# First mixture of a fused kernel: one pass over all tokens against an early and a late part, with results stored per block and gathered per tile

**Trace summary.** The page is one execution under the profiler, slowest core; times in us unless marked ns, Lnnn a source line. Parts: engine busy times, 40 slices in busy tenths (PEclk is TensorE's granted clock), DMA queues, the critical chain, the costliest instruction groups (busy, mean ns, idle before and its releaser), DMA issues.

```text
span 794.1 us, 18584 instructions
## 1 busy us (share of the span) xinstructions
PE 609.9 (77%) x4431; PEld 520.6 (66%) x4432; DVE 469.8 (59%) x1677; ACT 439.4 (55%) x1590; POOL 386.3 (49%) x531
## 2 busy tenths in 40 slices
PE   2888861009999999906799997499999861999993
PEld 1567661009999999803344553399998851999993
DVE  4577855007777777859951346256777744455552
ACT  2566651008898998804462233459777620676762
POOL 4047777756788888866620000000333464466663
PEclk9855655559999999957899999589999875999998
DMA  5801112113333333265530012561233254333330
GB/s 216 259 29 55 55 52 83 53 49 83 91 98 87 91 91 88 64 196 175 191 94 0 24 47 74 139 216 63 76 124 127 78 200 140 105 107 103 100 93 9
DMA packets 71805, 79.94 MB, mean 101 GB/s; under 512 B 11844, under 2 KB 57800, under 8 KB 71492
## 3 DMA queue, kind: packets, MB, share of 16 engines
q1 hardware_dynamic: 61044, 55.95, 23.8%
q0 software_dynamic: 10704, 23.33, 8.5%
HBM read 43.36 MB, written 36.34 MB: 100 GB/s over the span
## 4 chain that ended last, share of the span: by engine, by line
PE 32%; DVE 8%; issue 5%; ACT 5%; DMA 3%; POOL 2%; SPq 1%; POOLq 0%; DVEq 0%; ACTq 0%
PE ps L1087 6%; PE ps L1103 5%; PE ps L1249 5%; ACT gram_dn L908 4%; PE ps L1174 2%; PE ps L1230 2%; PE ps L1276 2%; PE ps L1176 2%; PE ps L1208 1%; PE ps L1209 1%; POOL out L634 1%; DVE H L1630 1%; PE ps L1181 1%; DMA attention_xf<-HT_A 1%; DVE X L1610 1%
## 5 line engine op out<-in xcount | busy, mean ns | idle before, releaser
L1087 PE MATMUL ps<-xT,uT 128*128 128x128 f32 x1288 | 174.9, 280 | 0.4
L1087 PEld LDWEIGHTS ps<-xT,uT 128*128 128x128 f32 x1288 | 160.4, 196 | 2.8 <-issue 2.7
L630 POOL DMA_INDIRECT expert_results<-O,dest x105 | 106.0, 1009 | 33.4 <-issue 27.3
L1079 PE MATMUL ps<-ident,XB 128*128 128x128 f32 x161 | 45.2, 281 | 65.3 <-DMA XB<-expert_slots 65.3
L604 POOL DMA_INDIRECT expert_slots<-pads,pos x12 | 12.2, 1020 | 165.9 <-DVE pos L1444 154.8
L1549 DVE SCALAR_TENSOR_TENSOR hid<-ps,uT,gate 128x128 f32<-128x128 f32 x210 | 63.9, 346 | 48.5 <-ACT gate L777 47.6
L760 ACT ACTIVATE xT<-ps 128x128 f32<-128x128 f32 x161 | 45.5, 283 | 69.1 <-PE ps L1079 57.4
L908 ACT ACTIVATE gram_dn<-ps 128x128 f32<-128x128 f32 x256 | 66.3, 313 | 30.1 <-PE ps L1234 30.1
L783 ACT ACTIVATE hid<-ps,uT 128x128 f32<-128x128 f32 x224 | 63.8, 368 | 33.9 <-PE ps L1087 33.9
L593 POOL DMA_INDIRECT expert_slots<-travel,pos x56 | 54.1, 967 | 50.1 <-DVE pos L1444 33.3
L634 POOL DMA_INDIRECT out<-O,dest x56 | 55.8, 997 | 42.7 <-POOL dest L615 29.5
(11 more groups left out here) (276 smaller groups left out, 1313.0 us busy)
## 6 DMA issues: line engine op xcount, KB each, us to landing
XB<-expert_slots SPq DMA_DIRECT2D x56, 130.0 KB
XB<-expert_slots SPq DMA_DIRECT2D x105, 66.0 KB
travel<-expert_results SPq DMA_DIRECT2D x14, 448.0 KB, 4.5
tokens<-X SPq DMA_DIRECT2D x7, 448.0 KB, 5.4
travel<-attention_x SPq DMA_DIRECT2D x32, 98.0 KB
travel<-attention_xf SPq DMA_DIRECT2D x32, 98.0 KB
gu_y<-in_wtab SPq DMA_DIRECT2D x1, 3088.0 KB, 16.4
X<-in_x SPq DMA_DIRECT2D x1, 2688.0 KB, 8.9
```

The costliest lines, as they stand in the source:

```text
L630: po.indirect_dma_start(out=results, out_offset=bass.IndirectOffsetOnAxis(ap=dest[u][:, 0:1], axis=0), in_=O[u % OUT_SLOTS][:, :], in_offs ...
L1079: nc.tensor.transpose(ps[u % 2][:, 0:BLK], XB[u][:, 0:C], ident[:, :]).then_inc(s["T"], 1)
L1087: ins = mm(ps[2 + u % 4][:, c * BLK:(c + 1) * BLK], WB[u % W_SLOTS][:, c * P:(c + 1) * P], xT[u % 2][:, :], start=True, stop=True)
```

**Starting point.**

| what | value |
|---|---|
| median of 3 runs | 795.42 us (794.74 to 798.25) |
| the profiled execution | 795.96 us, span 794.1 us |
| mean granted TensorE clock | 0.847 |
| busy | PE 609.9 us (77%), VectorE 469.8 (59%), ScalarE 439.4 (55%), GpSimd 386.3 (49%) |

**Computes.**

```python
x = x + class_conv(ln_c(x))                      # 1x1 convolution by class weights
t = to_tokens(x)                                 # (6272, 128)
h = ln_t(t)
logits = h @ router_w + router_b
top_w, sel = top_k(logits, 2); top_w = softmax(top_w)
for e in range(8):                               # each token counts in its 2 experts only
    gate, up = split(h @ Wgu[e] + bgu[e], 2)     # 128 -> 256 + 256
    out = ((up + 1) * gate * sigmoid(1.702 * gate)) @ Wd[e] + bd[e]
    acc += out * tok_w[:, e]
x = from_tokens(t + acc)
x = x + conv_and_attention(ln_c(x))              # 1x1, dilated 3x3, two channel attentions
x = to_tokens(x); x = x + mixture_top1(ln_t(x))  # a second mixture, 8 experts, 1 per token
```

**Modification.** The seven groups are split in four early and three late ones. Each part has its own sorted buffer, counts and table: 63 blocks and 49 blocks, together 112 in place of 105. The table of the early part is made between the routing of groups 3 and 4; the experts start when both tables are made and the early sends have landed, and wait for the late sends only at the load of block 63. Results are no longer scattered: VectorE writes them to a ring of eight blocks, and SP stores four blocks at a time in block order. VectorE works out where each token's two results lie (`find_homes`), and GpSimd gathers them with one indirect DMA for each tile and expert choice, 98 in all: 56 once the early blocks are stored, 42 once all are. In the stage of 1x1 convolutions VectorE weighs and adds the results tile by tile and does the scaling that GpSimd did; ScalarE does the normalising that VectorE did.

```diff
@@ -44,9 +44,17 @@
-NBLK = tuple((k * T - E) // BLK + E for k in TOPK)
+EARLY = 4
+def blocks_for(rows):
+    return (rows - E) // BLK + E
+PART_BLKS = tuple(blocks_for(TOPK[0] * GW * n) for n in (EARLY, GROUPS - EARLY))
+NBLK = (sum(PART_BLKS), blocks_for(T))
...
@@ -111,7 +119,8 @@
-        results = dram("expert_results", (2 * T + PADS * BLK, C))
+        slots_of = (slots[0], dram("expert_slots_late", (E * REGION + JUNK * BLK, RW)))
+        results = dram("expert_results", (NBLK[0] * BLK, C))
...
@@ -185,7 +194,10 @@
-        YK = [[travel[:, (2 * u + k) * GW:(2 * u + k + 1) * GW] for k in range(2)] for u in range(2)]
+        in_travel = [travel[:, i * GW:(i + 1) * GW] for i in range(4)]
+        in_gram = [gram_dn[:, :, :, :].rearrange("p u m c -> p (u m c)")[:, i * GW:(i + 1) * GW] for i in range(4)]
+        YK = [in_gram[0:3:2], in_travel[0:2], in_travel[2:4], in_gram[1:4:2], in_travel[0:2], in_travel[2:4], in_gram[1:4:2]]
+        YK_FREE = (0, 0, 0, 0, 2, 3, 4)
...
@@ -422,60 +437,90 @@
-            def experts_load(r):
-                sp.wait_ge(R[r]["tot"], 2)
+            def fill_pads(r, part, out):
+                sp.wait_ge(R[r]["tot"], 2 * part + 2)
                 for e in range(E):
-                    n = sp.value_load(cnt_i[0:1, e:e + 1], min_val=0, max_val=T)
+                    n = sp.value_load(cnt_i[0:1, part, e:e + 1], min_val=0, max_val=T)
                     rows = pads[:, e, :] if r == 0 else pad1[:, :]
-                    sp.dma_start(slots[r][ds(n + e * REGION, BLK), :], rows).then_inc(R[r]["pads"], 16)
-                last = (GROUPS, BATCHES)[r]
-                for g in range(last - ROW_SLOTS, last):
-                    sp.wait_ge(s_scat[g % ROW_SLOTS], sent(r, g))
-                sp.wait_ge(R[r]["pads"], 16 * E)
-                sp.wait_ge(s_junk, 32)
-                sp.wait_ge(R[r]["tab"], 1)
+                    sp.dma_start(out[ds(n + e * REGION, BLK), :], rows).then_inc(R[r]["pads"], 16)
+            def load_block(r, q, u, source):
+                at = sp.value_load(tab_r[0:1, ds(UNR * q + u, 1)], min_val=0, max_val=E * REGION + (JUNK - 1) * BLK)
+                earlier = UNR * (q - 1) + u
+                if r == 1:
+                    wait_from(sp, R[r]["dest"], earlier + 1)
+                    wait_from(sp, R[r]["O"], earlier + 1)
+                sp.dma_start(XB[u][:, 0:(RW, RW1)[r]], source[ds(at, BLK), :]).then_inc(s_xb[u], 16)
+            def keep_results(q, h):
+                half = UNR // 2
+                sp.wait_ge(R[0]["O"], UNR * q + half * (h + 1))
+                sp.dma_start(results[ds((UNR * q + half * h) * BLK, half * BLK), :].rearrange("(i p) c -> p i c", p=BLK),
+                             O_ring[:, h * half * C:(h + 1) * half * C].rearrange("p (i c) -> p i c", c=C)
+                             ).then_inc(s_kept[h], 16)
+            def first_experts_load():
+                for part in range(2):
+                    fill_pads(0, part, slots_of[part])
+                sp.wait_ge(R[0]["tab"], 2)
+                sp.wait_ge(R[0]["pads"], 16 * 2 * E)
+                sp.wait_ge(s_junk, 48)
+                for g in range(EARLY):
+                    sp.wait_ge(s_scat[g % ROW_SLOTS], sent(0, g))
+                def body(q, last_early, source):
+                    for u in range(UNR):
+                        if u == last_early:
+                            source = slots_of[1]
+                            for g in range(EARLY, GROUPS):
+                                sp.wait_ge(s_scat[g % ROW_SLOTS], sent(0, g))
+                        load_block(0, q, u, source)
+                        if not (isinstance(q, int) and q == 0) and u in (0, UNR // 2):
+                            keep_results(q - 1, 2 * u // UNR)
+                turn, at = divmod(PART_BLKS[0], UNR)
+                body(0, None, slots_of[0])
+                with sp.Fori(1, turn) as q:
+                    body(q, None, slots_of[0])
+                body(turn, at, slots_of[0])
+                with sp.Fori(turn + 1, NBLK[0] // UNR) as q:
+                    body(q, None, slots_of[1])
+                for h in range(2):
+                    keep_results(NBLK[0] // UNR - 1, h)
+                for h in range(2):
+                    sp.wait_ge(s_kept[h], 16 * (NBLK[0] // UNR))
+            def second_experts_load():
+                fill_pads(1, 0, slots[1])
+                for g in range(BATCHES - ROW_SLOTS, BATCHES):
+                    sp.wait_ge(s_scat[g % ROW_SLOTS], sent(1, g))
+                sp.wait_ge(R[1]["pads"], 16 * E)
+                sp.wait_ge(R[1]["tab"], 1)
...
-            experts_load(0)
-            def load_y(g, u):
-                for k in range(2):
-                    if not isinstance(g, int) or g >= 2:
-                        sp.wait_ge(c_add, g - 1)
-                    src = results[k * T:(k + 1) * T, :].rearrange("(b n) c -> b (n c)", n=NPIX)
-                    loaded = s_y_first[k] if isinstance(g, int) and g == 0 else s_y[u]
-                    sp.dma_start(YK[u][k], src[:, ds(g * GW, GW)]).then_inc(loaded, 16)
+            first_experts_load()
...
@@ -586,12 +631,13 @@
                 for g in range(GROUPS):
                     t = g % ROW_SLOTS
+                    out = slots_of[g >= EARLY]
                             po.indirect_dma_start(
-                                out=slots[0], out_offset=bass.IndirectOffsetOnAxis(ap=pos[t][:, k, n:n + 1], axis=0),
+                                out=out, out_offset=bass.IndirectOffsetOnAxis(ap=pos[g][:, k, n:n + 1], axis=0),
                                 in_=TG0[t][k][:, n, :], in_offset=None).then_inc(s_scat[t], 16)
...
@@ -623,65 +670,47 @@
-                        if r == 0:
-                            po.indirect_dma_start(
-                                out=results, out_offset=bass.IndirectOffsetOnAxis(ap=dest[u][:, 0:1], axis=0),
-                                in_=O[u % OUT_SLOTS][:, :], in_offset=None).then_inc(s_sc[u], 16)
...
+                        po.indirect_dma_start(
+                            out=tokens_out, out_offset=bass.IndirectOffsetOnAxis(ap=dest[u][:, 0:1], axis=0),
+                            in_=O[u % OUT_SLOTS][:, :], in_offset=None, bounds_check=T - 1,
+                            oob_is_err=False).then_inc(s_sc[u], 16)
+                over_blocks(po, 1, body)
+            def gather_results(g):
+                part = int(g >= EARLY)
+                source = (results[0:PART_BLKS[0] * BLK, :], results)[part]
+                wait_from(po, c_add, YK_FREE[g])
+                for n in range(ROW):
+                    for k in range(2):
+                        tile = g * ROW + n
+                        po.indirect_dma_start(
+                            out=YK[g][k][:, n * C:(n + 1) * C], out_offset=None, in_=source,
+                            in_offset=bass.IndirectOffsetOnAxis(ap=home[:, k, tile:tile + 1], axis=0)
+                            ).then_inc(s_got[got_of[g][0]], 16)
             send_two_ways()
-            send_back(0)
-            po.wait_ge(R[0]["wb"], NBLK[0])
+            for g in range(GROUPS - ROW_SLOTS, GROUPS):
+                po.wait_ge(s_scat[g % ROW_SLOTS], sent(0, g))
+            po.wait_ge(R[0]["tab"], 2)
+            for h in range(2):
+                po.wait_ge(s_kept[h], 16 * -(-PART_BLKS[0] // UNR))
+            for g in range(EARLY):
+                gather_results(g)
+            for h in range(2):
+                po.wait_ge(s_kept[h], 16 * (NBLK[0] // UNR))
+            for g in range(EARLY, GROUPS):
+                gather_results(g)
             for k in range(2):
                 ins = po.memset(pairs[k].rearrange("p (y q b) -> p y q b", y=SIDE, b=B)[0:64, :, 0, :], 0.0)
             ins.then_inc(c_zero, 1)
-            def weigh(g, u, k_th):
-                first = isinstance(g, int) and g == 0
-                if first:
-                    po.wait_ge(s_y_first[1], 16)
-                else:
-                    po.wait_ge(s_y[u], 32 * (k_th - 1 + u))
-                po.sem_inc(tick, 1)
-                for k in range(1 if first else 0, 2):
-                    y = by_pixel(YK[u][k])
-                    ins = po.tensor_tensor(y, y, wk[k][:, ds(g * ROW, ROW)].unsqueeze(2).to_broadcast((P, ROW, C)), ALU.mult)
-                ins.then_inc(s_yw, 1)
-            def over_norm(g, u, k_th):
-                po.wait_ge(c_h, g + 1)
-                po.wait_ge(c_n, g + 1)
-                wait_from(po, c_a2o[u], 16 * (k_th - 1))
-                po.sem_inc(tick, 1)
-                po.tensor_tensor(by_pixel(A2[u]), by_pixel(Hc[u]), rnrm[u][:, :].unsqueeze(2).to_broadcast((P, ROW, C)),
-                                 ALU.mult).then_inc(c_a2, 1)
-            def conv_step(g, u, k_th):
-                if there(g + 2):
-                    weigh(g + 2, u, k_th + 1)
-                over_norm(g, u, k_th)
-            po.wait_ge(R[0]["expd"], 2)
-            weigh(0, 0, 1)
-            weigh(1, 1, 1)
```

(219 more changed lines are left out.)

10 lines of the change are left out of this document (2 added, 8 removed).

**Predicted.** It took GpSimd's sends to bound the kernel before the experts, TensorE the experts, and a chain of results' return, VectorE's group steps and TensorE's tail thereafter; -26 + 10.5 - 4 = -19.5 us gave 776 us, range 761 to 789.

**Effect.** Change in run time: +4.0%.

The changed kernel takes 828.1 us (median of 4, 825.48 to 830.71) against 796.38 us: ratio 1.040, 95% interval 1.037 to 1.044. It is slower. The profiled execution has a span of 823.2 us, against 794.1.

A forecast was written before the change was run, and what follows sets the result against it.

The forecast's parts named there:

- The start: Before the experts: TensorE starts after the second table and its pads, near 150 us instead of 176: -26 us.
- Seven more blocks at 1.5 us each: In the experts: seven more blocks at 1.5 us each cost +10.5 us; the experts end near 321 us instead of 337.
- Results back and convolutions: From the experts' end to the first dilated tap: about 80 us where before 84; removed work gains only about 4 us.
- the last gather landed 55 us after the experts: After the experts: 42 late gathers take 50 us to issue, about 55 with store and landing.
- The prediction took 1.18 us: GpSimd's late gathers after the experts: issued at the pace of the sends, 42 x 1.18 = 50 us.
- The way to a slower kernel that was named: GpSimd's gathers: over 1.7 us each, 42 cost 22 us more; at 2.2 us, about 818 us; slower overall: chance 0.06.
- The sum: Whole kernel: start -26, seven more blocks +10.5, stage behind the experts -4, what follows unchanged: -19.5 us.

**Why the prediction was wrong.**

The prediction was 776 us, faster by about 20; the kernel takes 828.1 us, slower by 4.0%. The main cause is the place of the new stores in SP's program. SP issues both the loads of blocks and the stores of results, in order, and waits for a block's result ahead of each store. The next load is then issued 1.5 us after that result and lands 1.8 to 2.7 us later still, but TensorE has only 2.6 us of work left: it stands still once in every four blocks, for 0.6 to 1.75 us. With the same stores issued behind five more loads, and nothing else of substance changed, the experts took 171.6 us in place of 201.3, and the kernel 796.1 us in place of 828.1.

The Trainium skill's page "DMA: Bandwidth & Descriptors", section "Anatomy of one DMA — SWDGE (gpsimd) path", says that DMA engines do not wait on semaphores: the wait happens on the issuing sequencer, before dispatch. The trace agrees for SP's plain DMAs: the load that needed no result was issued at 207.64 us, behind the store that had waited until 206.27.

Point by point:

- **The start.** The prediction moved the first block from the last send (176.4 us) to the second table and its pads, near 150 us: -26 us. Measured: 152.0, -24.4. Right. With the loads made to wait for all sends the first block came at 176.3 again and the kernel took 852.7 us in one run, 24.6 more: the overlap moves the start by the 24.3 us that it was meant to.
- **Seven more blocks at 1.5 us each, +10.5 us.** This is the step that failed. The number of blocks was right, but the pace of before was carried over to a loop in which SP had got a new wait, and the sum had no term for that wait. A block took 201.3 / 112 = 1.80 us: +41.2 us for the stage, 30.7 more than forecast. With the stores later the pace was 171.6 / 112 = 1.53 us and the stage cost +11.5 us, close to the forecast.
- **Results back and convolutions, 80 us from the experts' last result to the first dilated tap, against 84 before.** That the late gathers set this stage's end was right, the size not: it took 94.8 us. With half of them left out it took 69.5 us. The prediction had the last gather landed 55 us after the experts; group 6 could be added only at 422.4 - 353.3 = 69.1 us. Of these 14 us, 8 are a wait that the prediction left out: the first late gather writes into buffers that VectorE must have added first, and started 11.9 us after the experts. With those results gathered into buffers that were free, it started 4.2 us after, and the stage took 86.7 us. The other 6 are the pace. The prediction took 1.18 us, 20 us divided by the 17 sends that touch that stretch, but by their starts the sends of the kernel before are 1.26 us apart (rows below this list), and 42 x 1.26 = 53 us in place of 50. The gathers themselves were (419.85 - 365.21) / 41 = 1.33 us apart, because five of them took 1.32 to 1.84 us in place of 0.95.
- **The way to a slower kernel that was named**, gathers of over 1.7 us each, did not occur. The kernel was slower for a reason that was not on the list.
- **The sum.** Forecast -26 + 10.5 - 4 = -19.5. Measured by the spans: -24.4 + 41.2 + 11.0 + 1.3 = +29.1.

Two sends in a row of the kernel before, in GpSimd's timeline:

```profile
139.54 0.96 POOL L593 DMA_INDIRECT expert_slots<-travel,pos  x1 [0.30 <-issue]
140.80 0.96 POOL L593 DMA_INDIRECT expert_slots<-travel,pos  x1 [0.30 <-issue]
```

Even without its stalls the change is a draw (796.1 against 796.0 us): 25 us gained at the start are given back as 11.5 us in the experts, with their seven more blocks, 11 us behind them and 2 in the rest. With the first late gathers' wait for buffers removed too, the kernel took 784.83 us, 1.4% faster than before.

**What to carry to other kernels.**

When an in-order engine that prefetches is given a new duty with a wait of its own, write down for each load behind that wait how many blocks the consumer has left when it is issued, and compare that with wait + issue + landing (here 1.5 us from the result to the load's issue and up to 2.7 to its landing, against 2.6 us of work: the rest of one block and one more). The same wait placed five loads later cost nothing that can be seen. The Trainium skill, "Trainium Kernel Development and Optimization", section "Key Constraints", notes that DMAs issued from several engines run on the same DMA engines and that this saves the sequencer's issue time only; here it was the sequencer's wait that cost the time, and no run here issued the stores from another engine.

Work that is moved from one side of a barrier to another still has to be paid where it lands: with 42 gathers of 1.25 us or more on one engine behind the experts, in place of plain loads and multiplications, the stage there took 94.8 us against 83.8. The first of such gathers should wait for nothing but its data. Look for free buffers before a gather is tied to a consumer's progress.

**What the runs showed that was not expected.**

A gather of 128 rows of 512 bytes from HBM took GpSimd 0.95 us with 0.30 us between two of them, a pitch of 1.25 us, the same as that of the sends, 1.26. Five of the 42 late gathers took longer, 1.32 to 1.84 us, and the mean pitch was 1.33. Four of these five overlap VectorE's scaling of a whole group, the work that GpSimd did before; beside VectorE's additions most gathers took 0.95 us. That the scaling is the cause is not shown: no run moved it. The first of the four, in the timelines of the kernel after:

```profile
374.03 1.83 POOL L691 DMA_INDIRECT travel<-expert_results,home  x1 [0.30 <-issue]
```
```profile
373.99 1.06 DVE L1711 TENSOR_TENSOR HT_A<-H,rnrm 128x896 f32<-128x896 f32 x1
```

SP has little time to spare even with the stores later. Its timeline there:

```profile
194.72 0.41 SPq L466 DMA_DIRECT2D expert_results<-HT_A  x1
196.04 4.05 SPq L460 DMA_DIRECT2D XB<-expert_slots  x4
200.28 0.41 SPq L466 DMA_DIRECT2D expert_results<-HT_A  x1
```

One store and four loads took it 200.28 - 194.72 = 5.6 us, and TensorE's four blocks took 4 x 1.53 = 6.1, so an SP that has fallen behind by a wait catches up only slowly.

The late sends and the early gathers, which share the DMA engines with the experts' loads, slowed the experts by little at most: with the stores later TensorE was busy 169.3 us of 171.6, while DMA traffic rose from 86 GB/s before to 113.
